# The upper halves of the attention probabilities cast on ScalarE instead of VectorE

## The diff under test

ScalarE issues the cast into `ph` directly behind its exponential of the same step, after waiting for the buffer, for its own exponential and, in a masked step, for GpSimd's mask. VectorE keeps the subtraction. Buffers, mask and `ORDER` stay as they are.

```diff
@@ scalar, event S @@
                 ins.then_inc(s_exp, 1)
+
+                if g >= NPB:
+                    e.wait_ge(s_pv, 2 * g - 2 * NPB + 2)
+                e.wait_ge(s_exp, g + 1)
+                if masked(g):
+                    e.wait_ge(s_mask, MASKS[g])
+                ident_act(ph[g % NPB][:], pf[g % 2][:]).then_inc(s_phi, 1)
@@ vector, event S @@
                 if g >= NPB:
                     e.wait_ge(s_pv, 2 * g - 2 * NPB + 2)
-                e.wait_ge(s_exp, g + 1)
-                if masked(g):
-                    e.wait_ge(s_mask, MASKS[g])
-                e.tensor_copy(ph[g % NPB][:], pf[g % 2][:]).then_inc(s_phi, 1)
                 e.wait_ge(s_phi, g + 1)
                 sub(pl[g % NPB][:], pf[g % 2][:], ph[g % NPB][:]).then_inc(s_p, 1)
```

More of the change, by code:

```diff
@@ L325, in build_nc @@
     s_wvhi = sem("wv_hi_done")
+    s_phi = sem("probs_hi")
     s_exp = sem("exp_done")
@@ L337, in build_nc @@
     s_bias = sem("bias_step")
-    s_phi = sem("probs_hi")
     s_p = sem("probs_split")
```

## What the kernel has to compute

```python
def _L0_attn_ref(x, Wq, bq, Wk, bk, Wv, bv, Wo, bo):
    q = (x @ Wq.T + bq).reshape(b, s, h, d)      # 16 heads of 64, windows of 256
    k = (x @ Wk.T + bk).reshape(b, s, h, d)
    v = (x @ Wv.T + bv).reshape(b, s, h, d)
    q = _rope_headaxis(q) / jnp.sqrt(jnp.float32(d))
    k = _rope_headaxis(k)
    ...
    scores = jnp.einsum('bcxhd,bcyhd->bhcxy', qc, k3)
    valid = (y >= xq) & (y <= xq + 2 * w) & (kpos >= 0) & (kpos < s)
    scores = jnp.where(valid[None, None], scores, -jnp.inf)
    probs = jax.nn.softmax(scores, axis=-1)
    ctx = jnp.einsum('bhcxy,bcyhd->bcxhd', probs, v3).reshape(b, s, e)
    return ctx @ Wo.T + bo

x = _layernorm(x + _L0_attn_ref(x, ...), axis=-1)
x = _layernorm(x + _L0_ffn_ref(x, weight, bias), axis=-1)   # block-quantised product
```

## The kernel as it stood

| | before |
|---|---|
| time, median of 3 runs | 1641.2 us (1639.51 to 1641.26) |
| the profiled execution's own time | 1642.66 us |
| its span, slowest core | 1641.1 us |
| PE busy | 1386.1 us, 84% |
| DVE busy | 953.9 us, 58% |
| ACT busy | 462.6 us, 28% |
| POOL busy | 396.1 us, 24% |
| casts of the upper halves on DVE (L786), 160 | 112.1 us, 700 ns each |
| lower halves on DVE (L714), 160 | 210.0 us, 1312 ns each |

### Its profile

How to read it: one execution, slowest core, us unless ns; L and a number is a source line. 1 busy time by engine, 2 the same in 40 slices (tenths; PEclk the granted TensorE clock), 3 DMA queues, 4 the chain that set the end, 5 groups by cost and what they waited for, 6 DMA issues and landing times.

```text
span 1641.1 us, 30083 instructions; the slowest of 8 cores (1626.4 to 1641.1 us)
## 1 busy us (share of the span) xinstructions
PE 1386.1 (84%) x11904; PEld 840.8 (51%) x11904; DVE 953.9 (58%) x1236; ACT 462.6 (28%) x726; POOL 396.1 (24%) x292
## 2 busy tenths in 40 slices
PE   4777799999999999999999998966637999889866
PEld 3444566566666656656656655544313444334332
DVE  3577555555565555555565566667535655665661
ACT  2222232333232232332233233333112232222221
POOL 0233221111111111112111112222134244353330
PEclk8888999999999999999999999966768999999998
DMA  8342210001000001000000000035131212201100
GB/s 243 95 108 58 57 51 24 27 8 49 24 11 21 11 25 35 21 27 24 8 24 11 8 11 11 11 87 168 41 93 46 77 63 66 77 26 52 39 13 39
DMA packets 74731, 77.69 MB, mean 47 GB/s; under 512 B 21600, under 2 KB 59744, under 8 KB 74336
## 3 DMA queue, kind: packets, MB, share of 16 engines
q1 hardware_dynamic: 74592, 75.76, 16.1%
HBM read 54.77 MB, written 20.97 MB: 46 GB/s over the span
## 4 chain that ended last, share of the span: by engine, by line
PE 37%; DVE 25%; issue 13%; POOL 11%; ACT 10%; DMA 2%; SPq 1%; DVEq 1%; ACTq 0%; POOLq 0%
PE pj L420 7%; PE pj L421 6%; PE pj L422 6%; PE pv L490 5%; PE sps L463 5%; DVE rz L795 5%; POOL pf L914 4%; ACT pf L653 4%; DVE xd L841 3%; POOL tq L926 2%; POOL tq L928 2%; DVE ph L786 2%; PE pj L435 2%; PE pj L436 2%; PE pj L437 2%
## 5 line engine op out<-in xcount | busy, mean ns | idle before, releaser
L914 POOL TENSOR_TENSOR pf<-pf,mask 128x256 f32<-128x256 f32 (+1 forms) x192 | 184.9, 977 | 788.3 <-ACT pf L653 788.3
L786 DVE CAST ph<-pf 128x1024 bf16<-128x1024 f32 x160 | 112.1, 700 | 207.2 <-POOL pf L914 191.1
L714 DVE TENSOR_TENSOR pl<-pf,ph 128x1024 bf16<-128x1024 f32 x160 | 210.0, 1312 | 17.3 <-DVE ph L786 0.9
L435 PE MATMUL pj<-wv_hi,xh 128*128 128x256 bf16 x640 | 183.3, 286 | 42.2 <-DVE va L714 30.9
L653 ACT ACTIVATE pf<-sps,killb 128x1024 f32<-128x1024 f32 (+2 forms) x232 | 187.9, 849 | 41.3 <-PE sps L463 24.8
L436 PE MATMUL pj<-wv_lo,xh 128*128 128x256 bf16 x640 | 183.1, 286 | 0.0
L437 PE MATMUL pj<-wv_hi,xl 128*128 128x256 bf16 x640 | 183.1, 286 | 0.0
L561 PE MATMUL pff<-wf_hi,xth 128*128 128x512 bf16 x256 | 103.3, 403 | 59.4 <-DVE xtl L860 41.4
L609 ACT ACTIVATE cst_hi<-cn,bcol 128x256 bf16<-128x256 f32 x64 | 32.5, 508 | 429.0 <-DVE cn L797 429.0
L490 PE MATMUL pv<-ph,va 128*64 128x256 bf16 (+1 forms) x1152 | 112.5, 276 | 45.9 <-DVE pl L714 33.3
L420 PE MATMUL pj<-xh,wk_hi 128*128 128x512 bf16 x320 | 124.2, 388 | 24.7 <-DVE va L714 8.3
(11 more groups left out here) (118 smaller groups left out, 2473.2 us busy)
## 6 DMA issues: line engine op xcount, KB each, us to landing
xst<-xt SPq DMA_DIRECT2D x20, 512.0 KB, 8.8
xr<-xq SPq DMA_DIRECT2D x16, 512.0 KB, 4.1
out<-ot SPq DMA_DIRECT2D x16, 512.0 KB, 2.9
raw<-wk SPq DMA_DIRECT2D x8, 512.0 KB, 4.0
raw<-wvt SPq DMA_DIRECT2D x8, 512.0 KB, 4.7
wfraw<-wf SPq DMA_DIRECT2D x16, 256.0 KB, 4.2
raw<-wq SPq DMA_DIRECT2D x8, 512.0 KB, 4.0
ctx_scr_hi<-cst_hi SPq DMA_DIRECT2D x64, 64.0 KB, 1.6
```

The source lines that it names most:

```text
L435: e.matmul(bank[:, 0:256], xh[:, xs], w_hi[:, w], start=(kc == 0), stop=False)
L714: sub = lambda o, a, b: e.tensor_tensor(o, a, b, op=ALU.subtract)
L786: e.tensor_copy(ph[g % NPB][:], pf[g % 2][:]).then_inc(s_phi, 1)
L914: ins = e.tensor_tensor(p, p, m, op=ALU.mult)
```

## A guess before measuring

The prediction took TensorE to bound the dense part and the ScalarE-VectorE turn the last pairs. Pair 7 about 12 us, pair 6 about 6 and evictions about 2 were given as +18 on 1641: 1658 us, 8 in 10 between 1640 and 1679.

## Measured

The edit cost 2.9% of the run time.

The changed kernel takes 1687.3 us (1686.69 to 1687.82, 4 runs) beside 1640.4 us (1638.45 to 1641.26, 4 runs): ratio 1.0288, 95% interval 1.0270 to 1.0305. In some executions a part of the cores is granted a lower TensorE clock than the rest and takes longer; the ratios leave such executions out where it shows in the time, and the other comparisons use cores without it. The forecast was 1658 us, within 1640 to 1679. The direction was right, but about 18 us were forecast and 47 us came.

A forecast was written before the change was run, and what follows sets the result against it.

The forecast's parts named there:

- The change adds about 1.06 us to ScalarE and takes 0.68 us off VectorE: Every step: moving the cast adds about 1.06 us to ScalarE and takes 0.68 us off VectorE.
- The steps no longer overlap: Masked steps: ScalarE waits for the mask before the next exponential; exponential, mask and cast run in series, about 4 us.
- In the last two pairs of heads 12 and 6 us: Last pairs, few or no fills: eight turns of pair 7 lose about 12 us, half-filled pair 6 about 6.
- its parts of a two-step turn: Last pairs: casts 1.05, two steps of 3.3 to 4, subtraction 1.22, reciprocal with product; 12 to 13 us instead of 11.
- its three terms, 12, 6 and 2: Whole kernel: pair 7 about 12 us, pair 6 about 6, delayed chunk evictions about 2; together given as about +18 us.
- From 205 to 1000 us TensorE is busy for 751 of 795 us, so there the chain has slack; evictions delayed by 0.4 us each, about 2 us: Dense part: shorter VectorE work buys next to nothing; chunk evictions delayed by 0.4 us each cost about 2 us.
- VectorE's relief could end near 1630 us: Last two pairs: VectorE's queue holds turns and evictions; 0.7 us per step returns over 40 steps; faster by over 0.2%, chance 0.13.
- the way to the other side: Strongest case for a faster kernel: VectorE's queue, not ScalarE's, holds turns and evictions, ending near 1630 us; chance 0.13.

## Afterwards

### Why the prediction was wrong in size

The main cause of the 47 us is that the change lengthened the chain from one reciprocal to the next, here called a turn: exponential, mask, cast, subtraction, reciprocal, the product `cn`, and back to ScalarE. The change put the cast behind the mask on the engine that must also make the next exponential, and let VectorE's subtraction wait for it, so the steps of a turn run one behind the other. The 63 turns grew from 14.91 to 15.60 us on average, 43.2 us in all between the first and the last reciprocal.

Two parts of this can be told apart. With ScalarE made to wait for the mask and to do an equally long cast that nobody reads, while VectorE kept the real cast, the same stretch of the kernel grew by 16.0 us on one core and by up to 23 on others: that is the order alone. The other 20 to 27 us came with the longer way from mask to subtraction, whose mean was 0.99 us in that kernel and 1.33 us with the change, 0.34 x 64 = 22 us. With one more wait in that kernel, of the subtraction for the cast that nobody reads, the stretch grew by 53.9 us over the kernel before. With each engine casting half of the columns it fell to 9 us under the kernel before. Set beside the kernel before, the way from mask to subtraction grew in the median, from 0.90 to 1.25 us, but not in the mean, 1.34 and 1.33 us: there VectorE's own earlier work had held up 18 of the 64 last subtractions. The time that the turns gained over the kernel before lies ahead of the end of their last mask.

**"The change adds about 1.06 us to ScalarE and takes 0.68 us off VectorE" in each step: right.** The cast took 1057 ns on ScalarE, 160 times, and had taken 700 ns on VectorE.

**"The steps no longer overlap": right in kind.** A masked step in series was put at 3.3 to 4 us; in a dense turn the second exponential started 3.29 us after the first instead of 1.26. By itself this ordering is worth 16 to 23 us of 43. The wait for the mask alone was worth nothing (937.8 us against 939.4 between the first and last reciprocal) and the unread cast alone 3 us; only together do they pass what VectorE's work hid.

**"In the last two pairs of heads 12 and 6 us": 18 forecast, 11.1 measured.** Pair 7 lost 5.3 us, not 12, pair 6 lost 5.9. Two of the two-step turns of pair 7 grew from 11.3 to 12.3 us, the low end of the 1 to 2 us forecast, the other two by 0.8 and 0.3; the three-step turns grew by 0.7 to 0.9 us, not by 2, and the last of the eight turns, which has no step left, by nothing. That an unmasked step has nothing to wait for was left out of the sum; how much of the difference this is, no run isolates. Two sums of the prediction are also off by themselves: its parts of a two-step turn, 1.05, twice 3.3 to 4, 1.22 and some 2.3 us for the reciprocal with its product, give 11.1 to 12.5 us and not 12 to 13, and its three terms, 12, 6 and 2, give 20 us and not 18.

**"From 205 to 1000 us TensorE is busy for 751 of 795 us, so there the chain has slack; evictions delayed by 0.4 us each, about 2 us": this step failed, and it made the miss.** Pairs 0 to 5 lost 32.1 us. TensorE was idle there for 43.6 us before, and all of that ended on VectorE at fixed places in each pair, directly behind a cast of `cn` on ScalarE, which is the end of this chain; so what lengthens the turn lengthens the wait. A high busy share hid a chain that had no slack in those places. In the four middle pairs of these six TensorE's waits grew from 29.4 to 40.0 us, 2.6 us per pair where the forecast had a third of a microsecond.

**Left out altogether: the clock.** In the same four pairs 5026 matmuls were busy for 491.82 instead of 482.05 us, 9.8 us more, the granted clock 0.96 instead of 0.98. Behind a wait of 1.82 us TensorE ran on at 1.00 (2.4 GHz); behind the 2.94 us that this wait had become it ran at 0.50, which is 1.2 GHz. Behind a wait of 3.40 us in the kernel before, the next 3 us had 0.56 already. Of 12 waits over 1.6 us in these pairs six were followed by a clock below 1.00 before, and all twelve with the change. With ScalarE waiting for the mask and making a cast that nobody reads, TensorE's waits in the four pairs were 34.1 us; on one core the clock stayed at 0.98 and busy time at 481.7 us, and on others busy time rose to 484.0 to 485.5 us, so most of these 10 us came only with the last lengthening. The Trainium skill, TensorE: Matmul & The Clock Gate, Part 1, gives these two levels for a busy and an idle TensorE and says that activity releases the throttle; by that rule a stall costs its own length and a slow stretch behind it, and the trace agrees (0.50 behind the longer stall, 1.00 behind the shorter one).

**"VectorE's relief could end near 1630 us", the way to the other side: not seen with the change.** The kernel in which the subtraction waits for an unread cast on ScalarE and VectorE keeps the real one took 10.7 us more than the changed one between the reciprocals; 7 of these are estimated to come from its cast ending later behind the mask, which leaves the relief some 4 to 6 us. Where the mask is absent relief did show: with the change in the 32 unmasked steps alone the stretch between the reciprocals was 931.2 to 937.4 us on four cores, 2 to 8 us shorter than the 939.4 us before.

Why the wait for the mask alone was free can in part be read in a pair of lines. In the kernel before, VectorE's subtraction ran beside GpSimd's mask of the next step (VectorE and GpSimd, timeline):

```profile
439.56 2.29 DVE L714 TENSOR_TENSOR pl<-pf,ph 128x1024 bf16<-128x1024 f32 x1
...
439.51 1.26 POOL L914 TENSOR_TENSOR pf<-pf,mask 128x512 f32<-128x512 f32 x1 [0.85 <-ACT pf L653]
```

It took 2.29 us instead of 1.23. With the wait for the mask alone the 160 subtractions took 1242 ns on average against 1312 before, and the mean way from mask to last subtraction fell from 1.34 to 1.08 us. After the change they take 1226 ns: 13.8 us of VectorE's time are given back because masks and subtractions no longer meet. The Trainium skill, SBUF — State Buffer, Who interferes with whom, says that a VectorE instruction with two SBUF inputs contends with a GpSimd instruction that reads SBUF, and that the one that starts first keeps the shared port pair to its end. The trace agrees to 0.15 us: the mask had 1.21 us left when the subtraction began, and the subtraction took 1.06 us longer.

### What to carry to other kernels

A busy share of 94% doesn't say that the other 6% are harmless: look what TensorE's remaining waits are released by, and if they all end on one chain, price a change by its length and not by the engines' load. Before moving an operation to an idle engine, write down the stretch from what releases it to what needs it, on the new engine, with the hand-overs; with the order on ScalarE the same, 0.34 us more in it cost 20 to 27 us here, although VectorE was relieved of 0.70 us in every step. Look at the mean of such a stretch beside its median, as a part of the turns can be held up by something else. When the stretch is what counts, dividing the operation between both engines shortens it (0.83 us), where moving it gave 1.25 us.

### What the runs showed of the hardware that was not expected

- The unread cast and the wait for the mask on ScalarE were almost free one by one (3 us and nothing) and cost 16 to 23 us together.
- Lengthening TensorE's stalls acted twice: of 20.3 us more in four pairs, 10.5 were waits and 9.8 were matmuls at a lower granted clock; where the stalls had grown by less than half as much (4.6 us), the second part was 0 to 3.5 us by core.
- A subtraction of 1.23 us on VectorE took 2.29 us when a GpSimd product of 1.26 us had started just before it.
